# A two-layer decoder: six int4 output blocks split for three short products, and DMA loads and unread products moved

## The chip, the cores and the metric

The kernel runs on the 8 cores of one Trainium2 chip, each core one batch element of the same program, with no exchange between them. The metric is the device time in microseconds (us) of the slowest core. A step's engines are TensorE (PE in the profile, PEld its weight loads), VectorE (DVE), ScalarE (ACT), GpSimd (POOL) and SyncE (SP), which here only issues DMAs.

## The reference

Two decoder layers on x of 128 tokens by 512 for each batch element. Each sub-block adds to x what it computes from a layernorm of x.

```python
x = x + self_attention(layernorm(x))      # int4 codes: w = (codes - 8) * scale per 128 rows and column,
                                          # 32 query heads, 8 key/value heads of 128, rotary, causal
x = x + cross_attention(layernorm(x), ctx, mask, position_bias)   # 32 heads of 128, own rmsnorm, + hidden
x = x + lora_moe(layernorm(x))            # softmax gate, 2 of 8 experts of rank 64
x = x + narrow_attention(layernorm(x))    # 32 heads of 16, rotary, causal
x = x + cross_attention_2(layernorm(x), ctx)   # biases bq, bkv, bo, 8 key/value heads of 128
x = x + lora_ffn(layernorm(x))            # 512 by 512, bias, one of 3 adapters by batch number
```

All of it is float32. The weights are some 80 MB per core, each read once.

## The kernel before

**Blocks.** Every weight is laid out in blocks of 128 x 2048 float32 (1 MB): four tiles of 128 x 512. `ORDER` is a written-out list of all blocks; `NUMBER` gives a block's place. SP loads them in that order, two DMAs of 512 KB each, into `RAW_SLOTS` = 5 raw slots (`WeightStream.load`, line 231). A load waits until the old block of its slot is done with: for a code block until TensorE has used it (line 222), for another until GpSimd's and VectorE's last subtraction from it (lines 225, 227).

**Split blocks.** A float32 block outside the first layer is turned into two float32r halves. ScalarE copies it to the high half (`high`, line 244, two copies of 128 x 1024), GpSimd subtracts for the first one or two tiles (`low_gpsimd`, line 252, 128 x 512 each), VectorE for the rest (`low_vector`, line 260). They go to one of `SPLIT_SLOTS` = 5 split slots. `product` (lines 147, 152) then makes twelve products for the four tiles: the high input with both weight halves, then, after `between()`, the low input with the high weights. `split_end(task)` says up to which block the helpers split when they come to `task`: three blocks ahead in the first layer.

**Code blocks.** The 20 blocks of the first layer hold int32 codes. VectorE turns them into float32 in the raw slot (`dequantize`, line 1163, one 128 x 512 instruction a tile), up to three blocks ahead. The row of scales for a tile is spread over the partitions by a product of TensorE into a PSUM bank (`broadcast_row`, line 603), two banks in turn, or for one tile in four from the fifth query block on by a DMA. `product_f32` (line 163) multiplies them whole, in float32, which the trace records as two instructions a product.

**A step.** The first layer has query blocks q 0 to 7 and output blocks o 0 to 7, four heads each. Step s of `attention` on TensorE: q s, then o s-2 (within which the probabilities of s-1 and, at its end, the queries of s are transposed, line 608), attention values of s-1 (line 776), scores of s (line 754). VectorE in step s (`self_attention_step`): two dequantizations, the reciprocal of the exponentials' sums, two more, the rotation of q s (lines 1237, 1242), four more, the row maximum of s. GpSimd adds the two parts of the rotation (line 1533). ScalarE copies the transposed probabilities (964) and queries (1000), the attention output (`out_high`, line 982), takes the exponentials (973) and normalizes them (1006). Each engine runs its own list in order; semaphores join them. In step 5 and 6 the context and the small weights are split too.

**SP's other loads.** The position bias of cross attention comes in eight pieces of 256 KB, three in flight, into `head_mask`; the first two of its places hold the stacked scales before. `bias_o` and `bias_ffn` are 2 KB rows spread over 128 partitions; they serve as places for spread scale rows in the first layer. All of them stand at fixed places among the block loads.

**Norms.** Behind each sub-block TensorE waits for VectorE's residual sum and centring. `stay_busy` (line 621) issues products there whose result nobody reads. ScalarE copies the transposed input (`norm`, line 943 or 948) in its own order, behind the high copies that stand ahead.

## Time and profile before

| | us |
|---|---|
| median of 3 runs | 406.99 |
| lowest, highest | 406.28, 410.52 |
| the profiled execution | 410.28 |
| its span (slowest core, 7) | 408.7 |
| spans of the eight cores | 403.4 to 408.7 |

The span is from the first to the last instruction of a core. The profile's times are measured from its start. All rows below are of core 7 where no other core is named.

### The profile page before, as it was taken

The page shows a single profiled execution, that of the slowest core. Times are in us where ns is not written, and L with a number is a line of the kernel's source. Part 1 is how long each engine was busy: PE and PEld are TensorE (multiplying, and loading weights), DVE is VectorE, ACT ScalarE, POOL GpSimd, SP SyncE. Part 2 cuts the span into 40 slices and gives each one's busy share as a digit, 9 for nine tenths or more (in the row PEclk, how much of TensorE's full clock was granted, in tenths as well). Part 3 has the DMA queues.
Part 4 walks back from the last instruction along what each step waited for, and adds up shares of the span by engine and source line. Part 5 has one row for each costly group of instructions (what it writes and reads, how often), then busy time and mean ns, then how long its engine had stood idle before and what let it go on. Part 6 is the DMA issues. An engine that isn't in the chain of part 4 may idle for free.

```text
span 408.7 us, 6469 instructions; the slowest of 8 cores (403.4 to 408.7 us)
## 1 busy us (share of the span) xinstructions
PE 374.9 (92%) x1713; PEld 269.5 (66%) x1713; DVE 292.7 (72%) x432; ACT 240.2 (59%) x542; POOL 146.5 (36%) x111
## 2 busy tenths in 40 slices
PE   1999998999999789889999989898899899999986
PEld 0554554555566567668878878686578577777764
DVE  0779567775575898779999969755794568887741
ACT  4013333444674678777878879466673468888530
POOL 0012111110323534344425467553800377656301
PEclk9999999999999899999999999989999999999998
DMA  6999899697889999999999999753375069980000
GB/s 198 290 285 255 189 293 267 172 255 226 242 273 234 283 283 310 317 284 296 334 305 311 289 343 303 237 151 103 105 194 167 1 183 212 253 281 1 2 0 26
DMA packets 28178, 89.44 MB, mean 219 GB/s; under 512 B 4288, under 2 KB 5056, under 8 KB 28144
## 3 DMA queue, kind: packets, MB, share of 16 engines
q1 hardware_dynamic: 27856, 88.52, 74.4%
q10 hardware_dynamic: 288, 0.52, 0.5%
q8 instruction: 15, 0.25, 0.3%
q14 instruction: 19, 0.16, 0.2%
HBM read 88.76 MB, written 0.26 MB: 218 GB/s over the span
## 4 chain that ended last, share of the span: by engine, by line
PE 69%; DMA 14%; DVE 7%; issue 5%; ACT 4%; SPq 1%; DVEq 0%; ACTq 0%; POOL 0%; POOLq 0%
PE proj_bank L147 12%; PE y_bank L163 8%; PE y_bank L147 8%; PE proj_bank L152 6%; DMA weights_raw<-weights_q 5%; PE proj_bank L163 5%; PE score_bank L754 4%; DMA weights_raw<-weights_o 4%; PE y_bank L152 3%; PE turn_bank L608 3%; PE outT_bank L776 3%; PE probsT_bank L608 3%; DMA weights_raw<-weights_v 3%; DVE weights_split L260 2%; DMA head_mask<-in_scales 2%
## 5 line engine op out<-in xcount | busy, mean ns | idle before, releaser
L252 POOL TENSOR_TENSOR weights_split<-weights_raw,weights_split 128x512 fp32r<-128x512 f32 x82 | 124.1, 1528 | 111.4 <-ACT weights_split L244 111.2
L244 ACT ACTIVATE weights_split<-weights_raw 128x1024 fp32r<-128x1024 f32 x114 | 116.7, 1054 | 32.0 <-DMA weights_raw<-weights_v 10.9
L260 DVE TENSOR_TENSOR weights_split<-weights_raw,weights_split 128x512 fp32r<-128x512 f32 (+1 forms) x89 | 118.2, 1361 | 14.6 <-ACT weights_split L244 12.8
L163 PE MATMUL y_bank<-weights_raw,v_step 128*128 128x512 f32 x88 | 44.0, 598 | 0.0
L147 PE MATMUL proj_bank<-weights_split,contextT 128*128 128x512 f32 x160 | 42.4, 405 | 0.7 <-DVE v_step L1372 0.7
L147 PE MATMUL proj_bank<-weights_split,xT 128*128 128x512 f32 x144 | 39.7, 420 | 3.2 <-ACT xT L943 2.0
L147 PE MATMUL y_bank<-weights_split,outT 128*128 128x512 f32 x144 | 36.8, 397 | 1.1 <-ACT outT L1116 0.6
L1533 POOL TENSOR_TENSOR q_tok<-direct,crossed 128x512 f32<-128x512 f32 x9 | 11.8, 1308 | 70.5 <-DVE crossed L1242 70.0
L147 PEld LDWEIGHTS proj_bank<-weights_split,contextT 128*128 128x128 f32 x160 | 29.4, 188 | 8.2 <-issue 2.1
L973 ACT ACTIVATE probs<-score_bank,neg_max 128x128 f32<-128x128 f32 x74 | 26.2, 367 | 13.5 <-DVE neg_max L1284 13.4
L147 PEld LDWEIGHTS proj_bank<-weights_split,xT 128*128 128x128 f32 x144 | 27.2, 199 | 9.2 <-issue 4.1
L147 PEld LDWEIGHTS y_bank<-weights_split,outT 128*128 128x128 f32 x144 | 26.6, 188 | 8.5 <-issue 2.3
L163 PE MATMUL proj_bank<-weights_raw,v_step 128*128 128x512 f32 x64 | 31.8, 592 | 0.0
L1284 DVE TENSOR_REDUCE neg_max<-score_bank 128x4 f32<-128x512 f32 (+1 forms) x19 | 12.8, 674 | 22.9 <-PE score_bank L754 21.3
L964 ACT ACTIVATE probsT<-probsT_bank 128x512 f32<-128x512 f32 (+1 forms) x24 | 13.8, 575 | 23.2 <-PE probsT_bank L608 23.1
L1163 DVE SCALAR_TENSOR_TENSOR weights_raw<-weights_raw,proj_bank 128x512 f32<-128x512 int32 x28 | 19.1, 682 | 7.0 <-DMA weights_raw<-weights_q 4.9
L163 PEld LDWEIGHTS y_bank<-weights_raw,v_step 128*128 128x128 f32 x88 | 16.3, 192 | 10.3 <-issue 9.1
L603 PE MATMUL proj_bank<-scales,row_choice 128*128 128x512 f32 x28 | 18.6, 663 | 4.9 <-DVE scales L1397 3.8
L1000 ACT ACTIVATE qT<-turn_bank 128x512 f32<-128x512 f32 x17 | 10.1, 594 | 20.7 <-PE turn_bank L608 20.7
L152 PE MATMUL proj_bank<-weights_split,contextT 128*128 128x512 f32 x80 | 22.2, 399 | 0.0
L152 PE MATMUL y_bank<-weights_split,outT 128*128 128x512 f32 x72 | 20.8, 411 | 0.0
L754 PEld LDWEIGHTS score_bank<-kT_all,qT 128*128 128x128 f32 x124 | 15.7, 191 | 7.5 <-issue 7.5
(228 smaller groups left out, 651.9 us busy)
## 6 DMA issues: line engine op xcount, KB each, us to landing
weights_raw<-weights_q SPq DMA_DIRECT2D x50, 512.0 KB, 8.6
weights_raw<-weights_o SPq DMA_DIRECT2D x50, 512.0 KB, 7.0
weights_raw<-weights_k SPq DMA_DIRECT2D x24, 512.0 KB, 11.1
weights_raw<-weights_v SPq DMA_DIRECT2D x24, 512.0 KB, 10.6
head_mask<-in_position_bias SPq DMA_DIRECT2D x8, 256.0 KB, 9.2
head_mask<-in_scales SPq DMA_DIRECT2D x4, 256.0 KB, 8.3
weights_raw<-weights_moe_a SPq DMA_DIRECT2D x2, 512.0 KB, 12.5
weights_raw<-weights_moe_b SPq DMA_DIRECT2D x2, 512.0 KB, 10.7
```

Of the source, the lines that this page charges most:

```text
L147: pe.matmul(out, stationary(HI, kt), moving(part, kt), start=first and kt == 0 and part == HI, stop=False, skip_group_check=True)
L152: done = pe.matmul(out, stationary(LO, kt), moving(HI, kt), start=False, stop=last and kt == KT - 1, skip_group_check=True)
L163: done = pe.matmul(out, stationary(kt), moving(kt), start=first and kt == 0, stop=last and kt == KT - 1, skip_group_check=True)
L244: act.activation(self.split_tiles(n, HI, half * h, half * (h + 1)), self.raw_tiles(n, half * h, half * (h + 1)), ACT.Copy).then_inc(self.h ...
L252: pool.tensor_tensor(self.split_tiles(n, LO, t, t + 1), self.raw_tiles(n, t, t + 1), as_f32(self.split_tiles(n, HI, t, t + 1)), ALU.subtra ...
L260: dve.tensor_tensor(self.split_tiles(n, LO, a, z), self.raw_tiles(n, a, z), as_f32(self.split_tiles(n, HI, a, z)), ALU.subtract).then_inc( ...
L603: pe.matmul(bcast_bank(r), row_choice[:, row:row + 1].broadcast_to([128, 128]), scales[:, r // SCALE_ROWS, :], start=True, stop=True).then ...
L608: last = pe.transpose(bank[:, h * 128:(h + 1) * 128], tok[:, h * 128:(h + 1) * 128], ident[:])
L754: last = pe.matmul(bank[:, h * 128:(h + 1) * 128], qT[:, h, :], keys, start=not masks, stop=True, skip_group_check=True)
L964: act.activation(probsT[:, cols_of(heads)], turned_probs(layer, s, part)[0][:, cols_of(heads)], ACT.Copy)\
L973: last = act.activation(probs_slot(layer, s)[:, h * S:(h + 1) * S], src[:, h * S:(h + 1) * S], ACT.Exp, bias=neg_max[:, slot(layer, s), h: ...
L1163: dve.scalar_tensor_tensor(raw, raw.bitcast(I32), 8.0, row, ALU.subtract, ALU.mult)\
```

## The change

1. `split_output`: the output blocks o 0 to o 5 of the first layer are, after dequantization, split like other blocks. ScalarE copies both halves, GpSimd subtracts for all four tiles (`pool_tiles` is `KT` = 4). TensorE multiplies them with `product`, and the scale rows due during such a block are spread in four places of it. ScalarE writes the attention output to `outT`'s high half, and VectorE gets `out_low` for it at the end of a step. `split_end` leaves such a block out if it is the last one of the look-ahead. A load into its raw slot waits for GpSimd.
2. SP: the first two pieces of the position bias are issued after q 7 and after o 5 of the first layer, `starts` alone in the first layer, `bias_v` behind the narrow attention's query block, and the two bias rows behind its output block.
3. The unread products ahead of a norm's transposes go from 4 to 6, and to 7 at the moe's.

```diff
--- before.py
+++ after.py
@@ -108,10 +108,24 @@
     return KT * len([m for m in CODE_NUMBER if m <= n + BCAST_AHEAD])
 
 
+SPLIT_OUTPUTS = STEPS - 2
+
+
+def whole(n):
+
+    return n in CODE_NUMBER and not split_output(*ORDER[n])
+
+
+def split_output(layer, kind, s):
+    return (layer, kind) == (SELFATT, "o") and s < SPLIT_OUTPUTS
+
+
 def pool_tiles(n):
 
+    if whole(n):
+        return 0
     if n in CODE_NUMBER:
-        return 0
+        return KT
     return 1 if ORDER[n][0] == CROSS0 else 2
 
 
@@ -123,11 +137,11 @@
 
     half = KT // 2
     return [(max(pool_tiles(n), half * h), half * (h + 1)) for h in range(2)
-            if n not in CODE_NUMBER and pool_tiles(n) < half * (h + 1)]
+            if not whole(n) and pool_tiles(n) < half * (h + 1)]
 
 
 DVE_LOW_BEFORE = [sum(len(vector_parts(m)) for m in range(n)) for n in range(BLOCKS + 1)]
-SPLIT_BEFORE = [sum(m not in CODE_NUMBER for m in range(n)) for n in range(BLOCKS + 1)]
+SPLIT_BEFORE = [sum(not whole(m) for m in range(n)) for n in range(BLOCKS + 1)]
 
 
 def as_f32(ap):
@@ -174,6 +188,8 @@
 
     n = NUMBER[task]
     end = n + BCAST_AHEAD + 1
+    if end < BLOCKS and split_output(*ORDER[end - 1]):
+        end -= 1
     beyond = SPLIT_SLOTS - BCAST_AHEAD
     return min(end + min(max(end + 1 - CODE_END, 0) // 2, beyond), BLOCKS)
 
@@ -218,7 +234,7 @@
             for half in range(2):
                 a, z = KT // 2 * half, KT // 2 * (half + 1)
                 old = n - RAW_SLOTS
-                if old in CODE_NUMBER:
+                if old >= 0 and whole(old):
                     sp.wait_ge(self.used, old + 1)
                 elif old >= 0:
                     if pool_tiles(old) > a:
@@ -235,12 +251,15 @@
         half = KT // 2
         for unit in self._take("high", 2 * end - hold):
             n, h = unit // 2, unit % 2
-            if n in CODE_NUMBER:
+            if whole(n):
                 continue
             if h == 0:
                 if n >= SPLIT_SLOTS:
                     act.wait_ge(self.used, n - SPLIT_SLOTS + 1)
-            self.wait_loaded(act, n, h)
+            if n in CODE_NUMBER:
+                self.wait_dequantized(act, n, half * (h + 1) - 1)
+            else:
+                self.wait_loaded(act, n, h)
             act.activation(self.split_tiles(n, HI, half * h, half * (h + 1)),
                            self.raw_tiles(n, half * h, half * (h + 1)), ACT.Copy).then_inc(self.high_done, 1)
 
@@ -425,7 +444,8 @@
 
         x_loaded, ident_loaded, context_loaded = sem("x_loaded"), sem("ident_loaded"), sem("context_loaded")
         scales_loaded = [sem(f"scales_loaded{i}") for i in range(2)]
-        rope_loaded, tables_loaded, rows_loaded = sem("rope_loaded"), sem("tables_loaded"), sem("rows_loaded")
+        rope_loaded, tables_loaded, rows_loaded = sem("rope_loaded"), sem("tables_loaded"), sem("bias_rows_loaded")
+        starts_loaded = sem("starts_loaded")
         small_loaded, causal_loaded, bias_v_loaded = sem("small_loaded"), sem("causal_loaded"), sem("bias_v_loaded")
         head_bias_loaded = [sem(f"head_bias_loaded{i}") for i in range(3)]
         stats_step, centered_ready, norm_turned = sem("norm_step"), sem("centered_ready"), sem("norm_turned")
@@ -513,7 +533,7 @@
 
         def lows(layer, s=0, part=1):
 
-            return outs(layer, s, part) - STEPS
+            return outs(layer, s, part) - (STEPS - SPLIT_OUTPUTS) * (layer != SELFATT)
 
         def at_wide(layer, s, part=1):
 
@@ -537,7 +557,7 @@
 
         tables = [(ln_weight, "ln_weight"), (mask_bytes, "mask"), (cos1, "cos1"), (sin1, "sin1"), (kv_rows, "kv_rows"),
                   (bias_q, "bias_q"), (bias_k, "bias_k"), (up_w, "ffn_up"), (batch_number, "batch_number")]
-        rows = [(bias_o, "bias_o"), (bias_ffn, "bias_ffn"), (starts_i, "starts")]
+        rows = [(bias_o, "bias_o"), (bias_ffn, "bias_ffn")]
 
         @block.sync
         def _(sp):
@@ -564,22 +584,24 @@
             for to, name in tables:
                 sp.dma_start(to[:], a[name]).then_inc(tables_loaded, 16)
             load(2 * RAW_SLOTS + 1)
+            sp.dma_start(starts_i[:], a["starts"].partition_broadcast(128)).then_inc(starts_loaded, 16)
             sp.dma_start(masked_scores[:], a["contextT"]).then_inc(context_loaded, 16)
             sp.dma_start(small_raw[:], a["small"]).then_inc(small_loaded, 16)
             for s in range(STEPS):
-                load(NUMBER[CROSS0, "v", s])
-                if s == 1:
-                    sp.wait_ge(stream.dequantized, KT * len(CODE_NUMBER))
-                    for to, name in rows:
-                        sp.dma_start(to[:], a[name].partition_broadcast(128)).then_inc(rows_loaded, 16)
+                load(NUMBER[CROSS0, "v", s] if s >= 2 else NUMBER[SELFATT, "qo"[s], 7 - 2 * s] + 1)
+                if s == 0:
+                    sp.wait_ge(scales_ready, 2)
                 if s >= 3:
                     sp.wait_ge(biased, s - 3 + 1)
                 if s == 2:
                     sp.wait_ge(stream.dequantized, KT * len(CODE_NUMBER))
                 sp.dma_start(head_mask[:, s % 3], a["position_bias"][s]).then_inc(head_bias_loaded[s % 3], 16)
-                if s == 5:
-                    sp.wait_ge(small_ready, 1)
-                    sp.dma_start(bias_v, a["bias_v"].partition_broadcast(128)).then_inc(bias_v_loaded, 16)
+            load(NUMBER[NARROW, "q", 0] + 1)
+            sp.wait_ge(small_ready, 1)
+            sp.dma_start(bias_v, a["bias_v"].partition_broadcast(128)).then_inc(bias_v_loaded, 16)
+            load(NUMBER[CROSS1, "q", 0])
+            for to, name in rows:
+                sp.dma_start(to[:], a[name].partition_broadcast(128)).then_inc(rows_loaded, 16)
             load(BLOCKS)
             for half in range(2):
                 cols = slice(half * D // 2, (half + 1) * D // 2)
@@ -624,7 +646,7 @@
 
                 waits = number > NORM_OF[CROSS0]
                 if waits:
-                    stay_busy(4)
+                    stay_busy(7 if number == NORM_OF["moe"] else 6)
                 for kt in range(KT):
                     if kt % 2 == 0:
                         pe.wait_ge(centered_ready, 2 * number + kt // 2 + 1)
@@ -686,7 +708,7 @@
                 n = NUMBER[layer, "o", s]
                 if layer == SELFATT and s == 0:
                     wait_read(pe, (SELFATT, "v", 1))
-                if layer == SELFATT:
+                if whole(n):
                     def each_code(h):
                         broadcast_between(n, h)
                         if h == 0:
@@ -698,6 +720,8 @@
                     return
 
                 def each(part, h):
+                    if h % 2 == 0:
+                        broadcast_between(n, h // 2 + 2 * part)
                     if part == HI and h % 2 == 0:
                         stream.wait_half_ready(pe, n, h // 2)
                     for half, heads in parts(layer, s):
@@ -978,8 +1002,8 @@
 
                 for part, heads in parts(layer, s):
                     act.wait_ge(attended, at(layer, s, part))
-                    to = outT_whole[:, cols_of(heads)] if layer == SELFATT else outT[:, HI, cols_of(heads)]
-                    act.activation(to, attend_bank(layer, s, part)[:, cols_of(heads)], ACT.Copy)\
+                    split = layer != SELFATT or split_output(layer, "o", s)
+                    act.activation(outT[:, HI, cols_of(heads)] if split else outT_whole[:, cols_of(heads)], attend_bank(layer, s, part)[:, cols_of(heads)], ACT.Copy)\
                        .then_inc(outT_high, 1)
 
             def keys_back(task):
@@ -1317,6 +1341,8 @@
                     rotate(tasks[1])
                 if q:
                     row_max(layer, s)
+                if s >= 1 and split_output(layer, "o", s - 1):
+                    out_low(layer, s - 1)
 
             def keys_of_step(s):
 
@@ -1373,7 +1399,7 @@
 
             def choose_adapter():
 
-                dve.wait_ge(rows_loaded, 16 * len(rows))
+                dve.wait_ge(starts_loaded, 16)
                 chain(dve.tensor_copy(starts_f[:], starts_i[:]), adapter_step)
                 chain(dve.tensor_tensor(begun[:], batch_number[:].broadcast_to([128, n_starts]), starts_f[:], ALU.is_ge),
                       adapter_step)
```

## Rows read from the trace of the kernel before

**Rows 1.** Engine shares; DMA and GB/s in 40 slices of 10.2 us (page).

```profile
PE 374.9 (92%) x1713; PEld 269.5 (66%) x1713; DVE 292.7 (72%) x432; ACT 240.2 (59%) x542; POOL 146.5 (36%) x111
...
DMA  6999899697889999999999999753375069980000
...
GB/s 198 290 285 255 189 293 267 172 255 226 242 273 234 283 283 310 317 284 296 334 305 311 289 343 303 237 151 103 105 194 167 1 183 212 253 281 1 2 0 26
```

**Rows 2.** Cores: span and mean granted clock.

```profile
core 0: 404.1 us, clock 0.992
...
core 7: 408.7 us, clock 0.987
```

**Rows 3.** Chain that ended last: start us, us, what, count.

```profile
110.00 1.72 PE y_bank L163 x4
...
178.00 1.87 PE proj_bank L147 x8
```

**Rows 4.** Groups of instructions: shapes, count, busy us, mean ns, idle before.

```profile
L252 POOL TENSOR_TENSOR weights_split<-weights_raw,weights_split 128x512 fp32r<-128x512 f32 x82 | 124.1, 1528 | 111.4 <-ACT weights_split L244 111.2
...
L244 ACT ACTIVATE weights_split<-weights_raw 128x1024 fp32r<-128x1024 f32 x114 | 116.7, 1054 | 32.0 <-DMA weights_raw<-weights_v 10.9 <-PE y_bank L152 7.6 <-PE proj_bank L152 6.3
...
L1265 DVE TENSOR_TENSOR outT<-outT_bank,outT 128x512 fp32r<-128x512 f32 x14 | 9.5, 680 | 0.0
```

**Rows 5.** Order of time, around step s = 4, four engines: start us, us.

```profile
84.45 0.69 DVE L1284 TENSOR_REDUCE neg_max<-score_bank 128x4 f32<-128x512 f32 x1 [2.58 <-PE score_bank L754]
...
88.66 0.75 DVE L1237 SCALAR_TENSOR_TENSOR direct<-proj_bank,factor,cos 128x512 f32<-128x512 f32 x1 [0.25 <-PE proj_bank L163]
...
82.47 0.60 ACT L1000 ACTIVATE qT<-turn_bank 128x512 f32<-128x512 f32 x1 [1.79 <-PE turn_bank L608]
...
90.34 1.28 POOL L1533 TENSOR_TENSOR q_tok<-direct,crossed 128x512 f32<-128x512 f32 x1 [9.83 <-DVE crossed L1242]
...
92.87 0.60 PE L608 MATMUL turn_bank<-ident,q_tok 128*128 128x128 f32 x4
```

**Rows 6.** Order of time, steps s = 6 and 7, four engines.

```profile
110.19 0.75 DVE L1237 SCALAR_TENSOR_TENSOR direct<-proj_bank,factor,cos 128x512 f32<-128x512 f32 x1 [0.25 <-PE proj_bank L163]
...
105.43 0.59 ACT L982 ACTIVATE v_step<-outT_bank 128x512 f32<-128x512 f32 x1
...
106.90 1.28 POOL L1570 TENSOR_TENSOR contextT<-masked_scores,contextT 128x512 fp32r<-128x512 f32 x1
...
113.71 0.60 PE L608 MATMUL turn_bank<-ident,q_tok 128*128 128x128 f32 x4
```

**Rows 7.** Order of time, first layer: SP's queue, TensorE.

```profile
58.45 0.80 SPq L231 DMA_DIRECT2D weights_raw<-weights_q  x2
...
69.49 0.47 PE L603 MATMUL proj_bank<-scales,row_choice 128*128 128x512 f32 x1 [1.09 <-DVE weights_raw L1163]
```

**Rows 8.** SP's queue, in time; DMA issues: count, KB, us to landing.

```profile
123.74 1.28 SPq L231 DMA_DIRECT2D weights_raw<-weights_v  x2
...
head_mask<-in_position_bias SPq DMA_DIRECT2D x8, 256.0 KB, 9.2
```

**Rows 9.** TensorE in time, cross attention's norm: core 1, core 0.

```profile
138.99 3.75 PE L147 MATMUL proj_bank<-weights_split,xT 128*128 128x512 f32 x8 [5.33 <-ACT xT L943]
...
134.68 2.06 PE L147 MATMUL proj_bank<-weights_split,xT 128*128 128x512 f32 x8 [1.27 <-ACT xT L943]
```

**Rows 10.** TensorE's waits, core 7: us in total, times, longest us.

```profile
PE outT_bank L768 <- ACT probsT L964: 5.2, 5, 2.9
...
PE turn_bank L631 <- DVE centered L1183: 2.9, 4, 1.0
```

**Rows 11.** Windows: busy us by engine, PE clock; core 7, core 0.

```profile
400.00:402.00 2.00, 2.00 (x6) 1.52 (x6) 0.21 (x1) 0.00 (x0) 1.40 (x2) 0.50 0.00 0
...
262.00:266.00 4.00, 4.00 (x12) 3.33 (x13) 1.58 (x5) 2.17 (x7) 2.52 (x2) 0.50 0.56 202
```

**Rows 12.** Order of time, GpSimd in the cross attention.

```profile
152.66 2.35 POOL L252 TENSOR_TENSOR weights_split<-weights_raw,weights_split 128x512 fp32r<-128x512 f32 x1 [2.24 <-ACT weights_split L244]
```

## The prediction

> **What bounds the kernel now.** I read the engine shares first, then the cores, then the chain that ended last, then each engine's order of time in the steps that the change touches. TensorE is busy 92% of the span; the next engine has 72% [rows 1]. The sixteen DMA engines are below nine tenths in several slices of the first 120 us, and at nine tenths or more in every slice from about 122 to 255 us [rows 1]. So there are two regimes. In the first layer (to 131 us) TensorE sets the pace and DMA has gaps. From there to about 255 us TensorE and DMA are both nearly full, and each core loses a few microseconds where a weight block lands late. After that TensorE runs nearly alone, with waits at the norms. The reported time belongs to the slowest of eight cores: core 7 spans 408.7 us, core 0 404.1 us [rows 2]. That spread is itself made of late blocks and of stretches at half clock, so a change can help the slow cores more than the fast ones.
>
> The profiled execution took 410.28 us, 1.6 us more than its span. It is a high one: the median is 406.99 us. I work the sum on the profile and carry it to the median at the end.
>
> **The split, on TensorE.** An output block in whole costs four float32 products. Two of them (4 records) take 1.72 us, so 0.86 each and 3.44 us a block; eight short products take 1.87 us, 0.234 each, so twelve cost 2.81 us [rows 3]. Six blocks: 6 x 0.63 = 3.8 us less, on the path, if nothing new is late.
>
> **The split, on the helpers.** Per step ScalarE gets two copies of about 1.0 us, GpSimd four subtractions, VectorE one of 0.68 us for the low half of the attention output [rows 4]. Rows 5 show an ordinary step (s = 4). ScalarE's query copy starts at 82.47 us; the two new copies follow it directly, since the block's dequantized tiles were done one step before, and end near 84.9. They delay the output copy to about 84.9 to 85.5, and the exponentials by some 0.2 us only, because these waited for the row maximum (84.45 plus 0.7) anyway. VectorE's new subtraction runs at 85.5 to 86.1, the four dequantizations and the reciprocal end near 88.6, and the rotation starts at 88.66 as before: it had waited 0.25 us there, and more ahead of the row maximum. GpSimd starts its four at about 83.95. Alone it needs 1.28 us for such an operation [rows 5, 6], so it ends at 89.1, ahead of the rotation's sum at 90.34. That sum ends at 91.6; the query transposes, at 92.87 now, can come 0.63 us sooner, at 92.24. So the first five split blocks keep their gain: 5 x 0.63 = 3.1 us. What would be late next is this sum, with 0.6 us to spare.
>
> The sixth block (step s = 6, read in step 7) does not. In step 6 ScalarE already has the first cross-attention block's halves to copy and then the small weights, and GpSimd has one tile of that block and the context's low part [rows 6]. Behind the two new copies ScalarE's output copy goes from 105.43 to about 107.3, and the exponentials end near 110.2, not 108.3. The reciprocal behind them moves the rotation from 110.19 to about 111.8, which ends at 113.4. GpSimd's own queue (five tiles and the context) ends at 113.0, so it is just covered. The sum then runs to 114.7 or, beside VectorE's two-input subtractions, to 115.0, and the transposes start at about 114.9 where they stood at 113.71. This step loses 1.2 us in place of gaining 0.63. First layer: 3.1 - 1.2 = 1.9 us less.
>
> One thing comes on top. A load now waits for GpSimd's last subtraction of the old output block and not for TensorE's use of it, which is some 5 us later. The load at 58.45 us that made TensorE idle for 1.09 us at 69.49 [rows 7] waits for the first output block; it goes out after its predecessor, at about 54.7. I take 0.8 of the 1.09 us; cores without that idle gain nothing. Sum for core 7: 2.7 us, for the others about 2.
>
> A page speaks against the choice of engine. The Trainium skill (GPSIMD Engine Reference, Engine selection) gives two-input elementwise work to VectorE, GpSimd being about twice as slow; the ratio here agrees, 1.28 against 0.68 us. By that rule the six blocks would put some 4 x 0.6 = 2.4 us a step on VectorE ahead of the rotation, where it has 0.25 us to spare: about 2 us lost a step, 407 + 6 x 2 = 419 us.
>
> **The position bias, the bias rows, bias_v.** Before, the two bias rows and the second position bias go out on SP directly ahead of the cross-attention block v 1, which is issued at 123.74 us. They are three transfers of 256 KB, as the position bias's row shows [rows 8], so 0.79 MB, which at the 283 GB/s of the slice from 133 us [rows 1] is 2.8 us of DMA time. Now the position bias goes out at about 88 us where DMA has gaps, the bias rows past 240 us. They are used at the last cross attention's norm, beyond 320 us, and DMA is at five tenths or less from 266 to 286 us [rows 1]; I take nothing, and at most their 1.9 us if the loads around them were urgent. The adapter starts go out alone some 70 us earlier, at nothing. bias_v (512 KB, 1.7 us) leaves the full stretch too; SP passes more loads before it and it is used near 300 us. SP's new wait for the second stack of scales stands at a point where those are long split: nothing.
>
> What this is worth: ScalarE must copy v 1 before it can copy the normed input, in order. On core 1 TensorE idles 5.33 us for that input, on core 0 1.27 us [rows 9]. Both of v 1's halves now land about 2.8 us sooner relative to the step: core 1's idle becomes some 2.5. The products behind core 1's idle run at half speed, eight in 3.75 us where core 0's take 2.06. Core 7 lies between in both. On core 7 I count 1 us of idle and 1.5 us of clock; bounds 0 and 3.
>
> Later core 7's attention products wait 5.2 us in all, 2.9 us at once, for the probabilities' copy [rows 10]. ScalarE's order explains it: it stands at a weight block that has not landed, ahead of that copy. All but 0.4 us of these 5.2 I put down to late blocks. The blocks should come earlier by the layer's shift (2 to 2.7 us) plus 2.8 us plus, behind 183 us, 1.7 us; TensorE comes earlier by 4 to 5 us. So I take 3 of the 4.8 us; bounds 0.5 and 4.8.
>
> **The unread products.** Two more (three at one norm) of 0.234 us ahead of the transposes: 0.47 to 0.7 us, into four idles of together 2.9 us, the longest 1.0 [rows 10]. At full clock they hide, with at most 0.1 us over. At half clock they would cost up to 0.6 us each norm. In return they may prevent what core 7 shows after that norm and core 0 in its moe stage: 2 us and 4 us at a granted clock of 0.50 (the 1.2 of 1.2 and 2.4 GHz) [rows 11], which loses 1.0 to 1.5 and 2.0 us. Bounds: plus 0.6 and minus 2.
>
> **The sum.** Core 7: 408.7 - 2.7 - 2.5 - 3 - 1.5 (clock at the end) = 399.0, plus 1.6 is 400.6 us. But another core would then be last. Core 0 has little of the late blocks: 404.1 - 2 - 0.7 = 401.4, plus 1.6 is 403.0 us if its 2 us of clock stay lost, 401.0 if not. Between 400.6 and 403.0 I take 401.8 us; that is 5.2 us (1.3%) below the median.
>
> **Rivals.**
> (a) The late blocks stay late. DMA is full from 122 us, so bytes taken away there may be filled by the other cores' requests, and earlier loads only queue. Then the first layer's 2 us is what remains: 407.0 - 2 = 405.0 us. For it: waits on different cores at different places. Against it: the bytes are directly ahead of the block that is late.
> (b) GpSimd is slower beside VectorE. In the cross-attention stage one such subtraction took 2.35 us [rows 12]. At 1.8 us each, the four end at 91.2 and the sum at 92.5, so five steps still gain 0.4 each, and in step 7 the transposes are 3.4 late: 1.4 us lost in the layer. With 3 us from the later stages that is 407.0 + 1.4 - 3 = 405.4 us. At 2.35 us all through, the sum ends at 94.6, 1.8 us late a step, and step 7's about 6 us late: 407.0 + 9 + 6 - 3 = 419 us, the slower side. The sign turns where one takes about 1.9 us: then the five steps gain nothing and step 7 loses 3.9. Against it: VectorE in the first layer reads mostly one operand from PSUM, and the row at 106.90 took 1.28 us. The Trainium skill (SBUF — State Buffer, Who interferes with whom) says that a VectorE instruction with at most one SBUF input does not contend with GpSimd and one with two does; the trace agrees, 1.28 us there and 2.35 us in the row of [rows 12].
> (c) The split is not ready in time and TensorE waits at each output block: 0.6 us lost a step, so no gain in the layer, 404 us from the rest.
> (d) All of it comes true and no core loses clock: 399 us.
>
> **Chances and range.** Forecast 0.50, (d) 0.12, (a) 0.17, (b) at 1.8 us and (c) together 0.12, (b) slower 0.09. A change of 1% (4.1 us) is about what a measurement of this kernel can tell from none. Forecast and (d) are over 1% faster: 0.62. (a), mild (b) and (c) lie within: 0.29. Slower: 0.09. The range from 398.0 to 407.0 leaves out the slower case and a strip below (d).
>
> **What would show it.** Right: in six output blocks twelve short products stand where eight float32 records stood; steps s = 2 to 6 are 0.6 us shorter each, step 7 about 1.2 us longer; core 1's 5.33 us idle falls below 3; the 2.87 us wait goes; half clock is rarer behind the norms. Wrong: GpSimd's subtractions in the first layer above 1.6 us, VectorE's rotation late in every step, a wait of TensorE for weights_split in an output block, or late blocks after 140 us as before.

## The result, and the profile after

The changed kernel took 407.44 us (median of 20 runs, lowest 406.21), the kernel before, timed beside it, 409.34 us (20 runs, lowest 406.11). The ratio is 0.995, 95% interval 0.993 to 0.997: 0.5% faster where 1.3% was forecast, and above the forecast range by 0.4 us. Some of that distance is the base: the forecast took 5.2 us off a median of three runs, 406.99 us; off 409.34 us the same 5.2 would have given 404.1, so 3.3 us are missing. In some executions the cores of one die show a lower granted clock and take some per cent longer; every ratio leaves these out, and as e4 had only one other (405.17 us), it has no ratio, and its later stretches are those of the four cores whose clock held. The profiled execution took 406.59 us. Three rows of the view of the cores, then the shares and DMA of the page:

```profile
core 0: 403.5 us, clock 0.995
...
core 3: 405.0 us, clock 0.996
...
core 7: 403.1 us, clock 0.995
```

```profile
PE 371.4 (92%) x1746; PEld 272.2 (67%) x1746; DVE 305.7 (75%) x438; ACT 249.3 (62%) x554; POOL 180.5 (45%) x135
...
DMA  7988698888884999999999999993365057890000
```

Core 7, the last before [rows 2], is 5.6 us shorter, core 0 only 0.6, and core 3 is now the last. TensorE has 33 instructions more than in [rows 1]: 24 for the six blocks (twelve short products for eight records) and nine unread ones. Its busy time on the slowest core fell by 3.5 us, in which the split, the unread products and the granted clock are mixed, while VectorE's rose by 13.0 and GpSimd's by 34.0 us. To see where the time went I read on each core when TensorE starts the norms' transposes and the scores of each head group of the first layer, and took the mean of the eight cores. All kernels of this study stand in the table (us; "0 to 1" is from the scores of step 0 to those of step 1; the expectations call the stretch 3 to 4 and 4 to 5 "steps 3 and 4" and 6 to 7 "step 7"; the cross norm is that of the cross attention, the expert norm that of the moe). Each row is one profiled execution.

| kernel | 1 to 2 | 2 to 3 | 3 to 4 | 4 to 5 | 5 to 6 | 6 to 7 | first norm to cross norm | to expert norm | to next norm | ratio to before |
|---|---|---|---|---|---|---|---|---|---|---|
| before | 11.42 | 11.56 | 11.11 | 11.11 | 10.42 | 10.42 | 126.66 | 130.60 | 17.60 | 1 |
| the change | 10.96 | 10.71 | 12.00 | 11.97 | 10.33 | 12.16 | 128.34 | 128.10 | 16.26 | 0.995 |
| e1 no split | 11.42 | 11.31 | 11.11 | 11.11 | 10.42 | 10.42 | 126.42 | 127.66 | 17.26 | 0.989 |
| e2 odd jobs early | 10.97 | 10.70 | 10.89 | 11.17 | 10.32 | 12.17 | 126.68 | 127.95 | 16.27 | 0.989 |
| e3 GpSimd writes only | 10.96 | 10.51 | 11.13 | 11.15 | 10.06 | 11.86 | 126.14 | 127.77 | 16.26 | 0.988 |
| e4 five split | 10.97 | 10.70 | 12.00 | 11.96 | 10.33 | 10.43 | 126.42 | 127.97 | 16.25 | - |
| e5 split alone | 10.97 | 10.96 | 12.00 | 11.96 | 10.33 | 12.16 | 128.94 | 129.06 | 16.24 | 1.002 |
| e6 four products | 10.97 | 10.98 | 12.00 | 11.96 | 10.33 | 12.16 | 128.65 | 128.42 | 16.46 | 1.000 |
| e7 jobs early, five split | 10.97 | 10.84 | 10.71 | 10.57 | 10.33 | 10.43 | 124.03 | 127.45 | 16.26 | 0.983 |
| e8 output copy first | 10.96 | 10.63 | 10.79 | 10.83 | 10.34 | 11.86 | 129.49 | 127.91 | 16.27 | 0.995 |
| e9 queues reordered | 10.96 | 10.82 | 10.70 | 10.57 | 10.33 | 10.64 | 123.88 | 127.55 | 16.27 | 0.985 |
| e10 rows moved only | 11.42 | 11.22 | 11.11 | 11.12 | 10.42 | 10.42 | 126.06 | 128.07 | 17.27 | 0.991 |
| e11 jobs early, no split | 11.42 | 11.42 | 11.11 | 11.12 | 10.42 | 10.42 | 126.83 | 127.87 | 17.28 | 0.991 |

From there the two next stages, 38.6 to 38.9 and 76.4 us, are the same in all. From the last norm to the end it is 9.8 us with the larger number of unread products, and 10.0, 10.2 and 10.4 before, in e5 and in e6, which have four (see e6). The change lost 1.7 us in the first layer and gained 2.5 and 1.3 us in the two stages behind it. The first layer was to gain 2. Of its six split steps two came as forecast, two lost 0.9 us each, one gained a tenth, one lost 1.7.

The column from the first to the cross norm also holds some 30 us ahead of the scores of step 0, which no kernel here was meant to change. They are 30.05 us before, 29.63 in the change, 29.3 to 30.4 in the others, and 27.5 to 32.2 on single cores. Half a microsecond in that column can therefore be chance; the columns of the steps are tighter. The steps alone lost 2.1 us.

One losing step, core 5, in order of time (start us, us, engine, line, what; in brackets the idle time ahead of it and what ended it): VectorE, then GpSimd, then TensorE.

```profile
83.99 0.69 DVE L1289 TENSOR_TENSOR outT<-outT_bank,outT 128x512 fp32r<-128x512 f32 x1 [0.40 <-ACT outT L1006]
84.60 0.59 DVE L1440 TENSOR_SCALAR pad_add<-mask_bytes 128x128 fp32r<-128x128 uint8 x1
85.11 0.27 DVE L1441 TENSOR_REDUCE row_any<-mask_bytes 128x1 f32<-128x128 uint8 x1
85.31 1.06 DVE L1442 TENSOR_SCALAR bias_q_scaled<-bias_q 128x32 f32<-128x32 f32 x1
86.28 0.68 DVE L1187 SCALAR_TENSOR_TENSOR weights_raw<-weights_raw,turn_bank 128x512 f32<-128x512 int32 x1
...
82.60 4.97 POOL L271 TENSOR_TENSOR weights_split<-weights_raw,weights_split 128x512 fp32r<-128x512 f32 x4 [2.56 <-ACT weights_split L263]
90.41 1.29 POOL L1559 TENSOR_TENSOR q_tok<-direct,crossed 128x512 f32<-128x512 f32 x1 [2.84 <-DVE crossed L1266]
...
87.10 0.47 PE L625 MATMUL turn_bank<-scales,row_choice 128*128 128x512 f32 x1 [1.27 <-DVE weights_raw L1187]
```

GpSimd does these four subtractions in 4.97 us, 1.24 each, as assumed. What is stretched is VectorE beside them: scaling 32 columns of the query bias takes 1.06 us, on all eight cores, where it took 0.17 before. It stands behind the new low half of the attention output and ahead of the dequantization, whose scale rows TensorE then waits for. The stretch before has the same form: the low part of the second scales takes 0.94 us, and a dequantization with a transferred row, which reads two operands from SBUF, 1.59. First the three in the kernel before, core 7, then the two in the change, core 5:

```profile
74.06 0.69 DVE L1397 TENSOR_TENSOR scales<-head_mask,scales 64x512 fp32r<-64x512 f32 x1
...
76.08 0.66 DVE L1163 SCALAR_TENSOR_TENSOR weights_raw<-weights_raw,bias_ffn 128x512 f32<-128x512 int32 x1
...
85.39 0.17 DVE L1416 TENSOR_SCALAR bias_q_scaled<-bias_q 128x32 f32<-128x32 f32 x1
```

```profile
72.71 0.94 DVE L1423 TENSOR_TENSOR scales<-head_mask,scales 64x512 fp32r<-64x512 f32 x1
...
74.96 1.59 DVE L1187 SCALAR_TENSOR_TENSOR weights_raw<-weights_raw,bias_ffn 128x512 f32<-128x512 int32 x1
```

The last step on the same core, ScalarE, VectorE, GpSimd and TensorE:

```profile
103.70 2.94 ACT L263 ACTIVATE weights_split<-weights_raw 128x1024 fp32r<-128x1024 f32 x3
106.54 0.59 ACT L1006 ACTIVATE outT<-outT_bank 128x512 fp32r<-128x512 f32 x1
107.02 1.06 ACT L263 ACTIVATE weights_split<-weights_raw 128x1024 fp32r<-128x1024 f32 x1
...
110.95 0.75 DVE L1261 SCALAR_TENSOR_TENSOR direct<-proj_bank,factor,cos 128x512 f32<-128x512 f32 x1
...
112.79 1.71 POOL L1559 TENSOR_TENSOR q_tok<-direct,crossed 128x512 f32<-128x512 f32 x1
...
114.65 0.63 PE L630 MATMUL turn_bank<-ident,q_tok 128*128 128x128 f32 x4 [1.19 <-POOL q_tok L1559]
```

Counted from the scores of step 6 (104.04 us here, 104.82 on the core of [rows 6]), the rotation stands at 6.9 us where it stood at 5.4, the transposes at 10.6 where they stood at 8.9. Besides, TensorE waits 0.52 us for a dequantized tile earlier in that step (core 3).

Behind the cross norm, core 5 shows the idle moved and shrunk: 0.22 us ahead of the first product, but 1.66 us for a low half a little later. Ahead of that first product the eight cores idled 0.75 to 5.33 us before (two of them in [rows 9]) and 0.21 or 0.22 us in the change.

```profile
135.63 2.08 PE L161 MATMUL proj_bank<-weights_split,xT 128*128 128x512 f32 x8 [0.22 <-ACT xT L967]
...
140.77 1.17 PE L161 MATMUL proj_bank<-weights_split,contextT 128*128 128x512 f32 x4 [1.66 <-DVE weights_split L279]
```

Summed from such rows of 0.25 us and more, TensorE's idle time in the 25 us behind that norm fell from 5.7 to 3.7 us a core, and in the 37 us behind that from 1.6 to 0.7.

### The profile page after: what moved, and what is told of

The parts are those of the page before. It is cut to its first block, busy times and chain, and to the rows that moved or that the text cites. A ratio compares the mean times of both kernels' runs of the same rounds, so it can differ in the third digit from the quotient of the medians.

```text
span 405.0 us, 6619 instructions; the slowest of 8 cores (401.7 to 405.0 us)
## 1 busy us (share of the span) xinstructions
PE 371.4 (92%) x1746; PEld 272.2 (67%) x1746; DVE 305.7 (75%) x438; ACT 249.3 (62%) x554; POOL 180.5 (45%) x135
## 4 chain that ended last, share of the span: by engine, by line
PE 64%; DVE 11%; issue 8%; DMA 6%; ACT 6%; POOL 3%; DVEq 0%; ACTq 0%; POOLq 0%; SPq 0%
PE proj_bank L161 12%; PE y_bank L161 9%; PE proj_bank L166 6%; DVE weights_split L279 5%; PE y_bank L177 4%; PE y_bank L166 4%; ACT weights_split L263 4%; PE score_bank L778 3%; PE turn_bank L630 3%; PE proj_bank L177 3%; PE probsT_bank L630 3%; POOL weights_split L271 3%; DMA weights_raw<-weights_o 2%; PE outT_bank L800 2%; PE proj_bank L643 2%
## 5 line engine op out<-in xcount | busy, mean ns | idle before, releaser
L271 POOL TENSOR_TENSOR weights_split<-weights_raw,weights_split 128x512 fp32r<-128x512 f32 x106 | 158.0, 1509 | 116.5 <-ACT weights_split L263 116.1
L263 ACT ACTIVATE weights_split<-weights_raw 128x1024 fp32r<-128x1024 f32 x126 | 127.5, 1052 | 18.3 <-PE y_bank L166 7.9
L279 DVE TENSOR_TENSOR weights_split<-weights_raw,weights_split 128x512 fp32r<-128x512 f32 (+1 forms) x89 | 124.5, 1436 | 10.5 <-ACT weights_split L263 8.3
L161 PE MATMUL y_bank<-weights_split,outT 128*128 128x512 f32 x192 | 50.6, 401 | 1.5 <-ACT outT L1140 0.6
L161 PEld LDWEIGHTS y_bank<-weights_split,outT 128*128 128x128 f32 x192 | 35.6, 188 | 12.7 <-issue 4.9
L161 PE MATMUL proj_bank<-weights_split,xT 128*128 128x512 f32 x144 | 37.6, 403 | 1.4 <-DVE v_all L1414 1.0
L166 PE MATMUL y_bank<-weights_split,outT 128*128 128x512 f32 x96 | 28.5, 412 | 0.0
L1570 POOL TENSOR_TENSOR factor<-var_eps,minus_half 128x1 f32<-128x1 f32 x5 | 2.7, 548 | 49.6 <-DVE var_eps L1239 49.4
L625 PE MATMUL proj_bank<-scales,row_choice 128*128 128x512 f32 x28 | 16.7, 596 | 5.7 <-DVE scales L1423 5.1
L1187 DVE SCALAR_TENSOR_TENSOR weights_raw<-weights_raw,turn_bank 128x512 f32<-128x512 int32 x28 | 19.1, 681 | 3.5 <-PE turn_bank L625 2.2
L997 ACT ACTIVATE probs<-masked_scores,neg_max 128x128 f32<-128x128 f32 x32 | 12.5, 391 | 14.5 <-DVE neg_max L1308 14.1
```

What stands on the lines that cost most here:

```text
L161: pe.matmul(out, stationary(HI, kt), moving(part, kt), start=first and kt == 0 and part == HI, stop=False, skip_group_check=True)
L166: done = pe.matmul(out, stationary(LO, kt), moving(HI, kt), start=False, stop=last and kt == KT - 1, skip_group_check=True)
L263: act.activation(self.split_tiles(n, HI, half * h, half * (h + 1)), self.raw_tiles(n, half * h, half * (h + 1)), ACT.Copy).then_inc(self.h ...
L271: pool.tensor_tensor(self.split_tiles(n, LO, t, t + 1), self.raw_tiles(n, t, t + 1), as_f32(self.split_tiles(n, HI, t, t + 1)), ALU.subtra ...
L279: dve.tensor_tensor(self.split_tiles(n, LO, a, z), self.raw_tiles(n, a, z), as_f32(self.split_tiles(n, HI, a, z)), ALU.subtract).then_inc( ...
L625: pe.matmul(bcast_bank(r), row_choice[:, row:row + 1].broadcast_to([128, 128]), scales[:, r // SCALE_ROWS, :], start=True, stop=True).then ...
```

## The experiments

**e1: no block split.** The transfers and unread products stay.

```
-SPLIT_OUTPUTS = STEPS - 2
+SPLIT_OUTPUTS = 0
```

> The changed kernel with no output block split: only the moved transfers and the unread products are left. Theory (the split's steps hold the first layer's loss): TensorE turns the cross attention's norm at 132.4 us on the mean of the cores, as before the change (changed kernel 134.2), or up to 1 us earlier, since the 1.09 us idle ahead of the first query block goes with the earlier load; the stretch from there to the expert norm keeps the changed kernel's 128.1 us (130.6 before) and the next one its 16.3 (17.6 before); ratio to before 0.988 to 0.991. Rival (the moved transfers delay the first layer, the split costs nothing): the cross norm stays at 134 us, ratio 0.995. Second rival (the later gain comes from the split's shifted load order): the stretch after the cross norm goes back to 130.6 us, ratio 1.0.

Measured: 0.989 (0.984 to 0.994), the cross norm at 132.23 us, then 127.66 and 17.26. The split is what costs the first layer, and the moved transfers and unread products without it are worth twice the whole change. One number missed: the stretch behind the expert norm kept 17.26 of before's 17.60, not 16.3. So the split has a gain there, told at the end.

**e2: the odd jobs early.** The scales' low part in step 3, mask and query bias in step 4 go ahead of the row maximum, where VectorE idles.

```
+                spare()
                 if q:
                     row_max(layer, s)
...
+                self_attention_step(s, {3: lambda: scales_low(1), 4: mask_and_bias}.get(s, nothing))
```

> The changed kernel with VectorE's odd jobs of steps 3 and 4 (low part of the scales; mask and query bias) ahead of the row maximum of their step, where VectorE waits for the scores, and no longer behind the low part of the attention output. Theory (these jobs, stretched beside GpSimd's subtractions from 0.2 to 1.0 us each, make the dequantizations of the next block late): the two steps of 12.0 us (scores of step 3 to 4, and of 4 to 5) fall to 10.6, the cross norm comes 2.8 us earlier, at 131.4 us, ratio 0.988. Rival (the amount of VectorE's work in these steps decides, wherever it stands): they stay at 11.6 us or more, ratio 0.994 to 0.995.

Measured: 0.989 (0.985 to 0.993). The two stretches fell from 12.00 and 11.97 to 10.89 and 11.17. On six and four of the eight cores they are 10.6 as expected; in the others VectorE waits for a block that lands late (core 2: 2.08 us for weights_q). The same bias scaling now takes 0.16 us, with GpSimd idle beside it, on core 2:

```profile
79.23 0.21 DVE L1438 TENSOR_SCALAR pad_add<-mask_bytes 128x128 fp32r<-128x128 uint8 x1
79.37 0.27 DVE L1439 TENSOR_REDUCE row_any<-mask_bytes 128x1 f32<-128x128 uint8 x1
79.56 0.16 DVE L1440 TENSOR_SCALAR bias_q_scaled<-bias_q 128x32 f32<-128x32 f32 x1
80.96 5.45 POOL L271 TENSOR_TENSOR weights_split<-weights_raw,weights_split 128x512 fp32r<-128x512 f32 x4 [2.80 <-ACT weights_split L263]
```

**e3: GpSimd only writes.** Zeros in place of the six blocks' low halves; the kernel leaves these halves out of the product.

```
+            if split_output(*ORDER[n]):
+                pool.memset(as_f32(self.split_tiles(n, LO, t, t + 1)), 0.0).then_inc(self.pool_low, 1)
+                continue
```

> The changed kernel with GpSimd writing zeros over the low halves of the six split blocks in place of its 24 subtractions (the low half of these six blocks' weights is left out of the product). Theory (GpSimd's reading of two operands holds VectorE up): VectorE's scaling of the query bias in step 4 goes from 1.06 us back to about 0.2, its dequantizations with a transferred row from 1.0 to 1.6 us back to 0.7, steps 3 and 4 from 12.0 us to 10.6, and the cross norm comes at 131 to 132 us, ratio 0.988. Rival (the added VectorE operation of 0.7 us a step and the order behind it decide, whatever GpSimd does): steps 3 and 4 stay above 11.5 us, ratio 0.993 to 0.995.

Measured: 0.988 (0.984 to 0.993). Order as in the change, GpSimd done in 1.93 us; core 5:

```profile
85.17 0.17 DVE L1445 TENSOR_SCALAR bias_q_scaled<-bias_q 128x32 f32<-128x32 f32 x1
...
86.54 0.66 DVE L1190 SCALAR_TENSOR_TENSOR weights_raw<-weights_raw,head_mask 128x512 f32<-128x512 int32 x1
...
82.82 1.93 POOL L272 MEMSET weights_split<- 128x512 f32 x4 [2.84 <-ACT weights_split L263]
```

The stretch 4 to 5 fell to 10.7 on four cores: all but a tenth of its loss was VectorE beside GpSimd's subtractions. The stretch 3 to 4 fell to 11.13 on every core, not to 10.6: 0.87 us of its loss was that, and the other 0.56 the order and amount of VectorE's work, which e2 removes. So both theories hold in that stretch. The kernel doesn't show a write beside VectorE's operations, since GpSimd is done at 84.75.

**e4: five blocks split.**

```
-SPLIT_OUTPUTS = STEPS - 2
+SPLIT_OUTPUTS = 5
```

> The changed kernel with five output blocks split, not six: that of step 7 is whole. Theory (step 7's loss is the queue of the sixth block's work on ScalarE, VectorE and GpSimd): the last step before the cross attention's norm shortens by 1.8 us less the split's own gain of 0.6, so the cross norm comes 1.1 us earlier than the changed kernel's 134.2, ratio 0.992. Rival (step 7 loses through the small transfer's and the context's work, which stands there anyway): the cross norm comes 0.6 us later, ratio 0.996.

The stretch 6 to 7 is 10.43 us, as without a split, and the cross norm comes at 132.37 us, 1.8 earlier. There is no ratio. The sixth block's work is the cause of the last step's loss, and the split had gained nothing there to give up.

**e5: the split alone.** Transfers and unread products as before.

```
-                load(NUMBER[CROSS0, "v", s] if s >= 2 else NUMBER[SELFATT, "qo"[s], 7 - 2 * s] + 1)
+                load(NUMBER[CROSS0, "v", s])
+                if s == 1:
+                    sp.wait_ge(stream.dequantized, KT * len(CODE_NUMBER))
+                    for to, name in rows:
...
-                    stay_busy(7 if number == NORM_OF["moe"] else 6)
+                    stay_busy(4)
```

> The split of the six output blocks alone: the transfers stand where they stood before the change, and TensorE has its four unread products again ahead of each norm. Theory (the split costs the first layer 1.75 us and gives nothing later; the gain of the later stages is the moved transfers'): the cross attention's norm at 134.2 us or up to 1 us later (the 1.09 us idle ahead of the first query block is back), then the 130.6 us of before to the expert norm and 17.6 us to the next, ratio 1.004 to 1.007. Rival (the split shifts the later loads and gives part of that gain): the stretch after the cross norm stays below 129.5 us, ratio 0.997 to 1.001.

Measured: 1.002 (0.999 to 1.005), less slow than the 1.004 to 1.007 expected. The first layer loses 2.3 us, but the stretch behind it is 129.06, between the two theories: TensorE's idle there is 4.4 us in place of 5.7. A core that comes later to blocks that land late waits less for them; that reading is argued, not isolated. The cores are far apart in that stretch, 126.8 to 133.7 us (core 0; without it the mean is 128.4). Three cores idle 1.36, 3.90 and 3.93 us ahead of the first product behind the cross norm. In no kernel whose bias rows were moved does any core idle over 0.22 us there.

**e6: four unread products.**

```
-                    stay_busy(7 if number == NORM_OF["moe"] else 6)
+                    stay_busy(4)
```

> The changed kernel with the four unread products of before ahead of each later norm, in place of six and seven. Theory (they hold TensorE's clock at the norms on the cores where it fell, and cost nothing since TensorE waits there): the stretch from the expert norm to the next goes from 16.3 back towards 17.6 us, on the cores whose granted clock falls to 0.5 there; the rest is unchanged; ratio 0.996 to 0.998. Rival (the products do nothing; the shorter stretch comes from the transfers that no longer stand beside it): 16.3 us on all cores, ratio 0.995.

Measured: 1.000 (0.998 to 1.003), above both. Seven cores keep 16.25 us behind the expert norm, so the shorter stretch is mostly not the products' gain. Core 1 has 17.87 us, with a granted clock of 0.68 over 264 to 268 us, a spell that cores 0 [rows 11] and 7 had before and none has with the change.

The larger difference stands where the expectation did not look, behind the last norm. Before, TensorE idles 0.55 us ahead of that norm's transposes on core 7, and some 2 us later the clock is at 0.50: eight products take 3.67 us. In the change six unread products reach up to the transposes, and the clock over 396 to 400 us is 1.00. Core 7 before, then in the change:

```profile
397.36 0.41 PE L631 MATMUL turn_bank<-ident,centered 128*128 128x128 f32 x2 [0.55 <-DVE centered L1183]
...
399.73 3.67 PE L147 MATMUL y_bank<-weights_split,xT 128*128 128x512 f32 x8
```

```profile
391.60 1.55 PE L643 MATMUL proj_bank<-causal,identR 128*128 128x512 f32 x6
393.24 0.41 PE L653 MATMUL turn_bank<-ident,centered 128*128 128x128 f32 x2
```

A core with this spell takes 11.4 us from the last norm to its end, one without 9.8. It stands on one core before, on two in e5 and on three in e6, the three kernels with four products, and on none of the 80 cores of the ten kernels with six. It is not a matter of the profiled executions alone: among the executions behind the ratios, 17 of 88 cores of e6 have a mean granted clock of 0.988 or less, and none of the change's 128. The time is that of the slowest of eight cores, so a spell of 1.6 us that stands on one core in four or five can count nearly in full.

So the products are worth up to 0.5%, by kernels that were not timed beside each other, and e6 says that without them the change is no gain. It also bounds the moved transfers where the split stands: e5 to e6 is 1.002 to 1.000, which the intervals do not part. The spell behind the cross norm, where no unread product was added, is as it was: seven cores before, six in the change, and the two others then have it at 157 us.

**e7: odd jobs early and five blocks split.**

```
+SPLIT_OUTPUTS = 5
...
+                spare()
```

> The changed kernel with VectorE's odd jobs of steps 3 and 4 ahead of the row maximum, and with five output blocks split, not six. Theory (the two losses of the first layer stand in different steps and add): 1.66 us for the odd jobs and 1.83 us for step 7, together 3.5 us off the changed kernel's first layer, so the cross norm at 130.7 to 131 us, total 402.5, ratio 0.984. Rival (what the first layer saves is waited for at the cross norm or by the late blocks of weights): the stretch after the cross norm grows from 128 to 129.5 us or more, ratio 0.988.

Measured: 402.48 us against 410.48, ratio 0.983 (0.979 to 0.986): the fastest kernel. The cross norm comes at 130.04 us, 4.2 earlier than in the change, and nothing of that is waited for later (127.45). The steps alone are 4.3 us shorter, more than the 3.5 expected, since fewer cores meet a late block than in e2. The losses stand in different steps and add.

**e8: the output copy first.** As e2, and in step 6 ScalarE's output copy ahead of the first cross block's copies; the context's low and the small weights' high part a step later.

```
+                        high((layer, "o", s - 2), hold=2 if (layer, s) == (SELFATT, 6) else 1)
```

> The changed kernel with the odd jobs ahead of the row maximum, and in step 6 the attention output's copy ahead of the high copies of the first cross attention block; the low part of the context and the high part of the small weights follow a step later. All six blocks stay split. Theory (step 7's loss is that queue, not the split): step 7 goes from 12.17 us to about 10.3, the cross norm comes at 130.3 us, ratio 0.984. Rival (the moved work stands in the way in step 7 and at the cross norm instead): the step is shorter by less than 1 us or the stretch after it longer by over 1 us, ratio 0.988 or more.

Measured: 0.995 (0.993 to 0.997), a miss. The output copy did come 1.0 us earlier in the step, and the stretch was 11.86 us still. On core 3, VectorE waits for the exponentials, which stand behind two more copies on ScalarE, and its reciprocal keeps the rotation behind it:

```profile
103.68 2.00 ACT L263 ACTIVATE weights_split<-weights_raw 128x1024 fp32r<-128x1024 f32 x2
...
107.18 0.18 DVE L1313 RECIPROCAL inv_sum<-exp_sum 128x4 f32<-128x4 f32 x1 [1.40 <-ACT probs L997]
...
117.09 0.47 PE L625 MATMUL turn_bank<-scales,row_choice 128*128 128x512 f32 x1 [2.53 <-POOL contextT L1597]
```

The last line is the price of the late context: from the scores of step 7 to the cross norm it is 21.98 us, where every other kernel has 18.2. On five cores the granted clock is at its lower level from 118 us on, behind such a wait, which is part of that.

**e9: the queues reordered.** As e2, and in step 6: two copies, output copy, exponentials, then the cross block's two copies; GpSimd's context part early, its cross tile behind the sum.

```
+                    if 2 <= s <= STEPS and not before_cross:
                         high((layer, "o", s - 2))
...
                         exps(layer, s)
+                    if before_cross:
+                        high((layer, "o", s - 2))
```

> All six blocks split, VectorE's odd jobs ahead of the row maximum, and step 7's queues in another order: in step 6 ScalarE copies the two halves of the attention's block, then does the four exponentials, and only then the two high copies of the first cross attention block; the high part of the small weights follows a step later; GpSimd does the low part of the context while it waits for ScalarE's first copy, and the first cross attention block's subtraction behind the rotated query. Theory (the last step's loss is the two high copies ahead of the exponentials on ScalarE, 2 us, by which the reciprocal and so the rotation on VectorE come late): step 7 falls from 12.17 us to 10.3, without a wait of more than 0.3 us for the rotated query, the rest of the layer is as with the odd jobs moved, the cross norm at 130.5 us, ratio 0.983. Rival (GpSimd's four subtractions of the sixth block hold the rotated query up wherever the copies stand): step 7 stays at 11.5 us or more, ratio 0.987.

Measured: 0.985 (0.982 to 0.988). The stretch 6 to 7 is 10.64 us with all six blocks split. GpSimd still does its four in 5.45 us, and the sum is in time; core 3:

```profile
102.71 2.03 ACT L263 ACTIVATE weights_split<-weights_raw 128x1024 fp32r<-128x1024 f32 x2
...
103.36 0.17 DVE L1316 RECIPROCAL inv_sum<-exp_sum 128x4 f32<-128x4 f32 x1
...
106.65 1.60 POOL L1563 TENSOR_TENSOR q_tok<-direct,crossed 128x512 f32<-128x512 f32 x1 [1.03 <-DVE crossed L1269]
...
105.76 1.15 PE L161 MATMUL y_bank<-weights_split,outT 128*128 128x512 f32 x4 [0.33 <-POOL weights_split L271]
```

With e3 (GpSimd free, 11.86) this shows that GpSimd's queue alone is worth 0.3 us, and that the two queues reordered are worth 1.5. ScalarE's order is the main part; that it would do without GpSimd's is not shown, as e9 moved both. TensorE's waits in that step are now 0.33 us for GpSimd's last tile and 0.12 for the rotated query, where they were 0.52 and 1.17 on core 3 of the change.

**e10: the bias rows moved, the position bias not** (and no split; `bias_v`, `starts` and the unread products as in the change).

```
-                load(NUMBER[CROSS0, "v", s] if s >= 2 else NUMBER[SELFATT, "qo"[s], 7 - 2 * s] + 1)
-                if s == 0:
-                    sp.wait_ge(scales_ready, 2)
+                load(NUMBER[CROSS0, "v", s])
```

> No block split; the bias rows stand behind the weights, and the later unread products are those of the change, but the position bias of the first two heads is loaded where it was before. Theory (the gain of the stretch after the cross norm comes mostly from the position bias and the bias rows no longer standing between the value blocks' loads): with the rows alone moved, half of it: 129 us where no move gave 130.6 and both gave 127.7; ratio 0.993. Rival A (the bias rows are all of it): 127.7 us, ratio 0.989. Rival B (the early position bias is all of it): 130.5 us, ratio 0.997.

Measured: 0.991 (0.988 to 0.993), the stretch 128.07 us. That is 2.5 of the 2.9 us of e1, nearer to rival A. The block v 1 is issued 9.66 us ahead of the cross norm on core 7 before, in e1 and in e10 alike, so it is not sent sooner; it lands sooner. Two things stand beside the bias rows in this number. `bias_v` moved too, but it was issued at 183 us, and 2.0 of the 2.5 us are idle time gone in the 25 us behind the norm, up to 158. And the second position bias, though in its old place of the list, went out 8 us ahead of v 1 and not 2, as SP's wait ahead of the rows went with them; its part is not isolated.

**e11: odd jobs early, no split.**

```
+SPLIT_OUTPUTS = 0
...
+                spare()
```

> No block split, and VectorE's odd jobs of steps 3 and 4 ahead of the row maximum. Theory (the jobs cost something only where the split's subtractions and the low part of the output stand beside them): steps 3 and 4 stay at 11.11 us, the cross norm at 132.2, ratio 0.989, as without the split alone; five split blocks on top of it are then worth 2.4 us. Rival (the jobs were late in the unsplit kernel too): the steps shorten by 0.3 us or more, ratio 0.987 or less.

Measured: 0.991 (0.989 to 0.994), both stretches at 11.1 us: the jobs cost nothing without the split. Against e7, five split blocks are worth 2.0 us in the steps, where 2.4 was expected. The 2.8 us between the two cross norms hold 0.8 from ahead of step 0, which the split does not touch.

## Why the prediction was wrong, step by step

- *TensorE's saving, 0.63 us a block.* Nearly right in size: the ordinary steps shorten by 0.46 and, where no block is late, 0.54 us. The step 5 to 6 shortens by 0.09 only, since TensorE waits 0.35 us there for GpSimd's last tile, mechanism (c) in one step.
- *"So the first five split blocks keep their gain."* This step failed, and with it the term of 3.1 us. It gave VectorE's operations their old lengths beside the new subtractions. Rows 5 show an ordinary step at s = 4 of the kernel before, where the odd jobs cost under 0.5 us and no GpSimd operation stood beside them. The new subtractions put one there. Two of the five steps lost 0.9 us each in place of gaining 0.63: 3 us of the 3.1. Without the odd jobs there (e2) both are 10.6 us where no block is late, as forecast, and without GpSimd's reads (e3) they are 11.1 and 10.7.
- *Rival (b), "VectorE in the first layer reads mostly one operand from PSUM".* I asked only whether GpSimd would be slowed. It was, a little: on seven cores three of the 24 subtractions took 1.72 to 1.77 us, above the 1.6 that I had named as a sign of being wrong, and the others 1.30 or less. None of the three stands in the step of s = 4. VectorE was slowed more, and "mostly" hid the operations that read all from SBUF: the bias scaling, the scales, the dequantizations with a transferred row. The Trainium skill (SBUF — State Buffer, Who interferes with whom) says that a VectorE instruction with two SBUF inputs contends with a GpSimd instruction that reads SBUF, that a tensor_scalar can enter a mode that does too, and that who issues first has the shared ports while the other blocks. The trace agrees: the bias scaling takes 0.17 us alone, 1.06 us beside the subtractions (e3 and the change). I had read the section for GpSimd's time alone, and had left out that its rule for one SBUF input holds only outside those modes; the bias scaling has one.
- *Step 7 loses 1.2 us.* Right in mechanism: ScalarE's two more copies delay exponentials, reciprocal, rotation. The rotation came 1.5 us late (1.6 said); the sum behind it took 1.71 us where 1.3 to 1.6 was taken, and the step lost 1.7.
- *The load that is no longer late, 0.8 us on one core.* The load does go out sooner (core 7: 55.1 us, not 58.5), and core 7's stretch 2 to 3 falls by 1.9 us (12.44 to 10.58). But in e1, where that load waits as before (59.0 us), core 7 has 11.11 us and no such idle either. Late blocks stand on other cores in every kernel, so the 0.8 us is not shown; of the 0.85 us on the mean, 0.54 is the split.
- *The moved transfers.* Right in place, small in size. The stretch from the cross norm to the expert norm gained 2.5 us on the mean and 3.4 on core 7, where 5.5 had been taken in all. The idle ahead of the normed input went on every core (core 7: 2.01 to 0.21 us), and so did the wait of 2.87 us. The half clock, 1.5 us of the sum, did not go: I took it to follow from that idle, but with the idle gone it stands later, behind other waits (core 5, 142 to 146 us: 0.59; core 7, at 157 us).
- *The unread products.* Right: the 1.5 us of clock at core 7's end came back, and the cost is not seen. By e6 this small term is what keeps the change ahead of the kernel before.
- *The stretch behind the expert norm.* No term of the sum. It gave 1.3 us, some 1.0 of it a chance meeting of two engines, told below: luck, not forecast.
- *The sum.* It starts from an execution of 410.28 us and ends on the slowest core of it, but is then set against the median of 406.99.

The sum by the measured terms: +1.7 - 2.5 - 1.3 = -2.1 us on the mean core, where the median moved by 1.9. With the 2 us of gain that the first layer was to have in place of its 1.7 of loss, the change would have come near its 1.3%.

## What to carry to other kernels

Before work is put on an idle GpSimd, list every VectorE operation that will run beside it and mark those that read only SBUF: each can wait out one GpSimd instruction, however small it is itself, and what counts is what queues behind it. Put such odd jobs into VectorE's waits first; here that gave 0.6%. And where a change has parts, time each: without its largest part this one was twice as good, and without its smallest, two or three unread products a norm, it was no gain. For a time that is the slowest of eight cores, count on how many cores a spell stands, not only what it costs on one.

## What the runs showed of the hardware

A race of some 0.1 us decides 1.0 us behind the expert norm. VectorE's 128x8 comparison takes 0.29 us when it starts 0.13 us or more ahead of GpSimd's subtraction, and 1.31 to 1.37 us, up to the subtraction's end, when the two start within 0.04 us of each other, whichever the record puts first. In the change, core 5 (VectorE, GpSimd), and then in e1:

```profile
269.96 0.29 DVE L1478 TENSOR_SCALAR share<-key,best_key,best 128x8 f32<-128x8 f32 x1
...
270.11 2.54 POOL L271 TENSOR_TENSOR weights_split<-weights_raw,weights_split 128x512 fp32r<-128x512 f32 x2 [2.33 <-ACT weights_split L263]
```

```profile
267.94 1.31 DVE L1478 TENSOR_SCALAR share<-key,best_key,best 128x8 f32<-128x8 f32 x1
...
267.92 2.55 POOL L271 TENSOR_TENSOR weights_split<-weights_raw,weights_split 128x512 fp32r<-128x512 f32 x2 [2.16 <-ACT weights_split L263]
```

On every core whose clock held, the kernels with a split fall on the short side (16.3 us) and those without on the long one (17.3), so 1.0 us of the change's gain there is this race, which was in no forecast. It is VectorE that shifts: counted from the norm's transposes, GpSimd's subtraction starts at 7.18 us in the change and at 7.17 in e1, VectorE's comparison at 7.03 and 7.19. The 0.16 us between come from an earlier meeting of the same kind: a 128x1 product of VectorE (L1464) takes 0.27 us in the change and 0.43 in e1, beside a subtraction that started 0.15 us later in e1, behind a ScalarE copy that was as much later. Why that copy is later without a split, half a layer on, stays open.
